# Two of the six stacking copies of each attention item, moved from SyncE's DMA queue to ScalarE's

**Trace summary.** One profiled execution on the slowest core, in us unless ns is written; L12 is line 12 of the kernel. 1 busy time (PEld: TensorE's weight loads), 2 busy tenths in 40 slices (PEclk: granted clock), 3 DMA queues, 4 the chain that ended last, 5 costly groups with the idle time before them and its releaser, 6 DMA issues.

```text
span 510.8 us, 13011 instructions; the slowest of 8 cores (494.7 to 510.8 us)
## 1 busy us (share of the span) xinstructions
PE 383.2 (75%) x4828; PEld 309.4 (61%) x4828; DVE 280.7 (55%) x929; ACT 206.2 (40%) x519; POOL 101.2 (20%) x175
## 2 busy tenths in 40 slices
PE   1459776777686878878999999885678548977686
PEld 0337555556574656657998898554556426655566
DVE  6556665654566776774422434764754235666442
ACT  1214343353343453445555566242333403342244
POOL 7321133211211232110000110122311201132110
PEclk9999888899978996899999999998988866997779
DMA  5675664550656332200000220515320353453300
GB/s 143 88 117 106 124 97 99 102 196 15 82 95 53 47 59 40 35 4 2 1 2 5 29 31 13 54 24 45 37 31 2 27 37 34 49 46 39 33 2 21
DMA packets 59060, 26.35 MB, mean 52 GB/s; under 512 B 50215, under 2 KB 56488, under 8 KB 58920
## 3 DMA queue, kind: packets, MB, share of 16 engines
q1 hardware_dynamic: 59000, 25.54, 34.2%
HBM read 10.02 MB, written 0.26 MB: 20 GB/s over the span
## 4 chain that ended last, share of the span: by engine, by line
issue 78%; POOL 16%; PE 2%; DMA 2%; ACT 1%; SPq 0%; POOLq 0%; DVE 0%; ACTq 0%
POOL PARTS L426 5%; POOL RSTD L402 4%; POOL XB L418 4%; POOL PT L421 3%; DMA ROW<-rows 2%; PE OB L1040 1%; PE T L1027 1%; POOL GATE L413 1%; ACT PT L840 0%; PE OB L1007 0%; PE MB L1017 0%; ACT L840 0%; POOLq L417 0%; POOL CRSTD L406 0%; POOLq L147 0%
## 5 line engine op out<-in xcount | busy, mean ns | idle before, releaser
L792 ACT ACTIVATE PT<-T 77x512 f32<-77x512 f32 (+1 forms) x144 | 81.1, 592 | 111.9 <-PE T L986 110.0
L508 DVE TENSOR_REDUCE NEGM<-S 128x4 f32<-128x308 f32 (+1 forms) x144 | 83.0, 595 | 26.9 <-PE S L972 25.6
L972 PE MATMUL S<-QKS 125*128 125x128 bf16 (+1 forms) x576 | 54.3, 232 | 37.4 <-DMA QKS<-PARTS 35.4
L972 PEld LDWEIGHTS S<-QKS 125*128 125x128 bf16 x576 | 40.6, 112 | 54.9 <-DMA QKS<-PARTS 39.4
L402 POOL TENSOR_TENSOR RSTD<-VE,NHALF 128x1 f32<-128x1 f32 x55 | 30.1, 548 | 210.9 <-DVE VE L456 210.9
L986 PE MATMUL T<-QKS 128*128 128x128 bf16 (+1 forms) x576 | 57.6, 236 | 8.7 <-DMA QKS<-MT 5.3
L426 POOL TENSOR_TENSOR PARTS<-QK,PARTS 128x256 bf16<-128x256 f32 x36 | 24.1, 669 | 184.6 <-ACT PARTS L827 184.6
L515 DVE RECIPROCAL REC<-OB 128x128 f32<-128x128 f32 x36 | 34.5, 957 | 40.4 <-PE OB L1007 40.3
L799 ACT ACTIVATE XT<-A,COL 128x128 f32<-128x128 f32 x55 | 25.2, 458 | 74.2 <-PE A L917 74.1
L986 PEld LDWEIGHTS T<-QKS 128*128 128x128 bf16 (+1 forms) x576 | 42.9, 117 | 19.0 <-ACT PT L792 6.4
L917 PE MATMUL A<-TILE,XN 128*128 128x128 f32 x55 | 19.9, 361 | 42.9 <-DVE XN L462 39.8
(11 more groups left out here) (125 smaller groups left out, 550.0 us busy)
## 6 DMA issues: line engine op xcount, KB each, us to landing
QKS<-PARTS SPq DMA_DIRECT2D x216, 64.0 KB
W<-weights SPq DMA_DIRECT2D x14, 512.0 KB, 4.9
ROW<-rows SPq DMA_DIRECT2D x1, 896.0 KB, 8.6
W<-weights SPq DMA_DIRECT2D x3, 256.0 KB, 6.5
QKS<-QKS SPq DMA_DIRECT2D x1, 640.0 KB, 8.2
QKS<-MT SPq DMA_DIRECT2D x36, 12.0 KB
X<-x SPq DMA_DIRECT2D x1, 320.0 KB, 3.6
TILE<-tiles SPq DMA_DIRECT2D x1, 320.0 KB, 4.6
```

The source lines that it names most:

```text
L508: nc.vector.tensor_reduce(NEGM[:, it.n % 2, u:H:4], S_BANK[u % 2][:, 0:4 * it.keys].rearrange("p (h k) -> p h k", h=4), AX.X, ALU.max, neg ...
L792: nc.scalar.activation(PT[0:it.keys, it.n % 2, 4 * u:4 * u + 4, :].rearrange("p h s -> p (h s)"), T_BANK[u % 2][0:it.keys, :], ACT.Exp, sc ...
L972: last = nc.tensor.matmul(bank[:, i * it.keys:(i + 1) * it.keys], stack_of(it, h, 0, MAX_AT, S), stack_of(it, h, 1, MAX_AT, it.keys), star ...
```

**Timings so far.**

| | us |
|---|---|
| time, median of 3 runs (lowest, highest) | 514.29 (511.57, 515.36) |
| span of the profiled execution, slowest core | 510.8 |
| spans of the 8 cores | 494.7 to 510.8 |
| TensorE matmul busy | 383.2 (75%) |
| VectorE busy | 280.7 (55%) |
| ScalarE busy | 206.2 (40%) |
| GpSimd busy | 101.2 (20%) |
| packets of the DMA queue, share of 16 engines' span | 34.2% |

**Task.**

```python
def _mha(h, ctx, Wq, Wk, Wv, proj_w, proj_b, causal):
    q = (h @ Wq).reshape(Bq, Tq, H, D)
    k = (ctx @ Wk).reshape(Bq, Tk, H, D)
    v = (ctx @ Wv).reshape(Bq, Tk, H, D)
    scores = jnp.einsum('bqhd,bkhd->bhqk', q, k) * SCALE
    if causal:
        scores = jnp.where(mask, scores, -jnp.inf)
    attn = jax.nn.softmax(scores, axis=-1)
    out = jnp.einsum('bhqk,bkhd->bqhd', attn, v).reshape(Bq, Tq, E)
    return out @ proj_w + proj_b
```

**Modification.** ScalarE issues products 4 and 5. It waits for the same stack to be free and for the low parts. Unheld pairs go out at the end of the step, behind the first and middle parts; held pairs behind the first exponential of the next step. SyncE keeps products 0 to 3, the maxima and the weights.

```diff
--- before.py
+++ after.py
@@ -334,12 +334,6 @@
                 sp.dma_start(QKS[DH * r:DH * (r + 1), it.turn % STACKS, :, :, :],
                              PARTS[:, it.n % 2, qa:kb + 1:kb - qa, :]).then_inc(sem[f"stacked{it.turn % STACKS}"], 16)
 
-            def stack_low(it):
-                wait(sp, *all_to("qk_low", it.n))
-                for r in (4, 5):
-                    stack_product(it, r)
-
-            held = []
             for n in STEPS:
                 cur, nxt, far = item(n), item(n + 1), item(n + 2)
                 new, old = AFTER.get(n - 1), item(n - 1)
@@ -350,8 +344,6 @@
                       .then_inc(sem[f"m_stacked{nxt.turn % STACKS}"], 16)
                 if n >= -SLOTS + 3 and pieces:
                     load(*pieces.pop(0))
-                if held:
-                    stack_low(held.pop())
                 if new and new.att:
                     sp.wait_ge(sem[f"stack_cleared{new.turn % STACKS}"], 16 if new.turn % STACKS == 3 else 4)
 
@@ -362,11 +354,6 @@
                     wait(sp, *all_to("qk_mid", new.n))
                     for r in (1, 2, 3):
                         stack_product(new, r)
-                    if cur and cur.att and far and far.att and new.n - new.before == SLOTS:
-
-                        held.append(new)
-                    else:
-                        stack_low(new)
                 if n == -SLOTS + 1:
 
                     sp.wait_ge(sem["stack_cleared1"], 4)
@@ -817,6 +804,18 @@
                     nc.scalar.activation(PARTS[:, p, 0:4:3, :], A1[:, 0:2 * S].rearrange("p (i s) -> p i s", i=2), ACT.Copy)\
                       .then_inc(sem["qk_copied"], 2)
 
+            def stack_low(it):
+
+                act.wait_ge(sem[f"stack_cleared{it.turn % STACKS}"], 16 if it.turn % STACKS == 3 else 4)
+                if it.turn >= STACKS:
+                    wait(act, *all_to("st_psum", ATT_ITEMS[it.turn - STACKS].n))
+                wait(act, *all_to("qk_low", it.n))
+                for r in (4, 5):
+                    qa, kb = PRODUCTS[r]
+                    kb += 3
+                    act.dma_start(QKS[DH * r:DH * (r + 1), it.turn % STACKS, :, :, :],
+                                  PARTS[:, it.n % 2, qa:kb + 1:kb - qa, :]).then_inc(sem[f"stacked{it.turn % STACKS}"], 16)
+
             def exps_table():
 
                 nc.scalar.activation(TABLE[:, :], NHALF[:, :], ACT.Exp).then_inc(sem["table_set"], 1)
@@ -847,8 +846,10 @@
                     nc.scalar.activation(GATED[:, it.n % 2, c, :], T_BANK[0][:, c * S:(c + 1) * S],
                                          ACT.Gelu_apprx_sigmoid, bias=col("h0", NC + c)).then_inc(sem["gate_done"], 1)
 
+            held = []
             for n in STEPS:
                 cur, nxt, new = item(n), item(n + 1), AFTER.get(n - 1)
+                far = item(n + 2)
                 if n == -SLOTS + 2:
                     act.wait_ge(sem["c_psum"], 1)
                     nc.scalar.activation(CXT[:, :, :].rearrange("p b c -> p (b c)"), T_BANK[0][:, 0:SLOTS * C], ACT.Copy)\
@@ -856,6 +857,10 @@
                 if cur and cur.att:
                     for u in range(4):
                         exps(cur, u)
+                        if u == 0 and held:
+                            stack_low(held.pop())
+                elif held:
+                    stack_low(held.pop())
                 if kind_is(cur, "geglu"):
                     gate(cur)
                 if kind_is(cur, "ffn"):
@@ -884,6 +889,11 @@
                         exps_table()
                     if new and new.att:
                         mid_parts(new)
+                if new and new.att:
+                    if cur and cur.att and far and far.att and new.n - new.before == SLOTS:
+                        held.append(new)
+                    else:
+                        stack_low(new)
                 if n == -SLOTS + 3:
                     act.wait_ge(sem["cn_psum"], 1)
                     nc.scalar.activation(CXNT[:, :, :].rearrange("p b c -> p (b c)"), T_BANK[1][:, 0:SLOTS * C], ACT.Identity,
```

**Outcome.** The kernel now needs 1.2% more time.

The changed kernel took 519.09 us (median of 4 runs, 517.23 to 521.38) against 513.63 us for the kernel before in the same comparison (median of 4): a ratio of 1.0121, 95% interval 1.0078 to 1.0163. It is slower, by 1.2%.

What follows compares the result with a forecast made beforehand. It took TensorE's wait for the six stacked copies, 44 us of the span at most, as the part the change acts on: 514.3 - 12 + 7 = 509.3 us, predicted as 509.5 us, between 499 and 520.

Steps and rivals of the forecast that it cites:

- 12 us won back from TensorE's wait for the stacked products: In layer 0 and the later layers, where waits reach 3 to 4 us: 12 us back from 44.
- 7 us for ScalarE's extra work in the steps with feed-forward items: Unheld steps: ScalarE waits 0.67 us for low parts plus 1.45 us of issue; some 13 at half exposure of 1 us.
- 44 us on the slowest core: TensorE's waits before the scores, 35.4 us at plain and 8.9 us at masked ones: 44 us of the span at most.
- a pair forecast to leave 1.2 us earlier: Later layers: the pair leaves beside products 2 and 3, about 1.2 us earlier; two queues may also overlap.
- about 3 us earlier: Layer-1 held step: the pair, issued behind the first exponential instead of behind the maxima, goes out about 3 us earlier.
- gains nothing: Layer 1: the next pair begins near 188.5 instead of 188.11, against a DMA wait of only 0.94 us; no gain.
- The rival for the slow side: ScalarE's issues block, second exponential 0.5 us later in some 16 held steps (8 us), 6 us back: 523 us; over 1% slower 0.22.

**Why the prediction was wrong.**

The forecast was 509.5 us, as 514.3, less 12 us won back from TensorE's wait for the stacked products (the six copies that lay an attention item's operands on top of each other), plus 7 us for ScalarE's extra work in the steps with feed-forward items. Measured were 519.09 us against 513.63, a ratio of 1.0121 (1.0078 to 1.0163): the other side.

**The main cause.** The change costs time at two places. In the 12 of 36 steps where the pair of products 4 and 5 had been held back, it now goes out *ahead* of the next item's maxima copy, 12 KB that TensorE needs first. That copy lands late: TensorE waited 14.0 us for it in the mean of the cores, 5.3 before, and layer 1 took 72.4 us in place of 68.0. With the pairs issued as early by SyncE, and none by ScalarE, layer 1 took 72.6 us and the wait was 16.5 us. With ScalarE issuing them behind the fourth exponential in place of the first, layer 1 took 69.2 us, and with SyncE issuing them at their old place 67.6. So it is the order of the copies, not the queue. And in the three expert steps ScalarE's wait for the low parts and its two issues (together a gap of 2.38 us) exceed its slack (0.97 us) ahead of the next hidden activations: on cores at full clock that stretch grew from 99.4 to 99.7 us to 102.3 to 102.5 us, and to 101.3 to 102.0 us with only these three pairs moved. With the 12 held pairs and the 3 expert pairs back on SyncE the loss was gone (ratio 1.0017, 0.9975 to 1.0060). With only the 12 back the kernel took 517.87 us, a ratio of 1.0161 whose interval (0.9999 to 1.0324) leaves the total unclear, while its expert stretch was as long as the changed kernel's. That the three expert pairs cost time rests on that stretch: alone they moved the total by a ratio of 1.0021 (0.9966 to 1.0076).

**Right: what the copies were waited for.** The forecast took TensorE's wait for products, 44 us on the slowest core, as all that could be won. In the mean of the cores it fell from 38.5 to 17.5 us, more than the 12 us that were forecast, and in a layer-2 step the scores started 1.3 us sooner, for a pair forecast to leave 1.2 us earlier. But 11.1 us of the fall were in layer 0, and only 2.8 us (19.1 to 16.3) in layers 2 and 3, from which the forecast had expected much of its gain.

**Wrong: that the wait won is time won.** This is the step that failed. The forecast placed the held pair "about 3 us earlier" and looked only at who waits for it, never at what it would overtake. In layer 0 the wait for products went from 11.1 us to nothing, but 5.6 us came up at the maxima copy and 4.0 us at the exponentials. The sum of all TensorE's waits there hardly fell (15.8 to 15.3 us); the 2.3 us that layer 0 became shorter went with a granted clock of 0.930 in place of 0.886. In layer 1 the wait was only 2.7 us from the start, so that early pairs could win almost nothing, and 4.0 us more at the maxima copy and 3.6 us more at the exponentials replaced it. Of these the maxima copy is the one that costs: with the pairs as early on SyncE the wait for exponentials stayed at 0.2 us, and layer 1 was as long. The forecast that layer 1 "gains nothing" was the right way to read the small wait; the loss was missed, since the maxima copy was named only as what stood ahead of the pair, and not as what would stand behind it. In layers 2 and 3 the same trade, products against exponentials, came out even (178.1 us both). By the forecast's own terms: for 12 us won back, layer 0 gave 2.3 and the later layers nothing; for 7 us lost, the experts took 2.3; and 4.4 us in layer 1, put at nothing, were not in the sum.

The Trainium skill, "DMA: Bandwidth & Descriptors", section "Issuing engines are not separate DMA queues", says that copies started by the scalar, sync or gpsimd engine run on the same 16 DMA engines and interleave. The runs are in keeping with it: with the pair ahead of the maxima copy TensorE waited 16.5 us for that copy where one queue issued all, and 14.0 us where two did.

The clock adds to it. In one layer-1 step TensorE was all but idle for 2.1 us, and its next 3 us ran at a granted clock near 0.5. Over layer 1 all TensorE's waits rose by 2.7 us (13.4 to 16.1) and the stretch by 4.4; the granted clock was 0.927 before and 0.903 after, in the mean of the cores.

**Half right: ScalarE's price in steps with a feed-forward item.** The forecast was some 13 such steps at half an exposure of 1 us each, 7 us. The mechanism is there in the three expert steps: at full clock that stretch grew by 2.2 us in the mean with their pairs alone moved (99.5 to 101.7), about 0.7 us each, and by 2.9 us with all pairs moved, one of which lies near its end in layer 2's attention. In the others no cost shows in the total: the 21 pairs elsewhere moved the time by a ratio of 1.0017 (0.9975 to 1.0060).

**The rival for the slow side** was that ScalarE's issues would block on a full queue and delay the second exponential in some 16 held steps; there are 12. They did not block: on the slowest core the median issue was 636 ns on ScalarE and 620 ns on SyncE, and the longest of ScalarE's on any core was 1.9 us. And a second exponential that comes later does no harm by itself: with ScalarE made to work for 1.15 us there, and no copy moved, layer 1 took 67.3 us. Its 523 us lay nearer to the measured time than the forecast did, but not for its reason.

**Open.** The kernel with the held pair behind the fourth exponential took 522.18 us, though its mean span was 509.0 us, next to the changed kernel's 508.6. How the two costs add up on the slowest core isn't resolved to better than a few us: the mean span rose by 4.4 us, the time by 5.5.

**What to carry to other kernels.**

Before a copy is issued earlier, list the copies that it will overtake: a small one that is waited for next (here 12 KB) can pay for the large ones ahead of it, here whether they went out on its own queue or on the other. Judge an extra issue on a compute engine by the engine's slack just there (0.97 us against 2.38), not by its busy share (40%). And a wait of TensorE's in the list is not time to be won until the next wait behind it has been read: in the mean of the cores 21 us less of the wait for products came with 24 us more of three others (8.7 for the maxima copy, 13.6 for the exponentials, 1.9 for hidden activations).

**What the runs showed of the hardware.**

- A 12 KB copy issued right behind six copies of 64 KB was of use to TensorE 5.2 us after its issue with one queue, 6.2 us with two, in one layer-1 step each. Over all waits for it between 80 and 230 us on the eight cores (36 and 38 of them) the medians were 5.3 and 5.5 us. With the last two of the six behind it, TensorE started 3.5 us after the issue without a wait.
- Two activations of 1.15 us together between the first and second exponential cost layer 1 nothing (67.3 us, 68.0 before), as the later three then ran without gaps. A stretch of 2.1 us with TensorE all but idle was followed by some 3 us at half clock.
